# A graph-attention and expert network on one core: the first stage as a pipeline over chunks of x, in one program with the spread check and the attention stage

## The edit

The first stage becomes functions for each engine that are called at the head of the attention stage's program, with the spread check after them; the two program ends between the stages are gone. x comes in six chunks of 2 to 5 tiles, and statistics, root, scale, product and output of different chunks are interleaved; the per-tile loops are unrolled. Normalizing goes from VectorE to ScalarE; the output of the product goes from ScalarE to VectorE, which adds the bias there, and the product with the row of ones is gone. The tile bounds are counted: for each bound ScalarE takes the sign of (bound - dst) over all edges with a sum, 24 times 125 x 400, one product with ones sums over the partitions, and VectorE makes the table of starts from it; the per-tile comparisons on VectorE and one of the two reductions on GpSimd are gone. TensorE has 60 products of zeros at the start. The bias parts are split on 128 partitions and laid out by DMA. The first two edge windows are loaded before the flag is read. The exponential of a node's own edge moves into a branch that is not taken here.

```diff
+    XCHUNKS = ((0, 2), (2, 5), (5, 10), (10, 15), (15, 20), (20, 25))
+    ROOT_AT = (0, 0, 3, 8, 13, 18)
+    WARM, COUNTS_FIRST, STARTS_AT = 60, 12, NT - 1
+    BJ1, BJ = HID // 128, (HID + NX * C) // 128
...
+        def pool0(pool):
+            def iota(ap, pattern, cm):
...
+            chain = Chain(pool, p_chain)
+            pool.wait_ge(biases_in, 32)
+            for part in range(3):
+                chain(pool.tensor_copy(b_parts[:, part, :], b_in))
+                if part < 2:
+                    chain(pool.tensor_tensor(b_in, b_in, b_parts[:, part, :], ALU.subtract))
+            pool.memset(b1parts[:, :], 0.0)
+            chain(pool.memset(bdparts[:, :, :], 0.0))
...
+            pool.wait_ge(gm_ready, 1)
+            nc.gpsimd.partition_all_reduce(gall[:, :, :].rearrange("p a h -> p (a h)"),
+                                           gmax.rearrange("p a h -> p (a h)"), PT, RMAX).then_inc(gm_all, 1)
+            pool.wait_ge(far_known, 1)
...
+        def sync0(sp):
+            sp.dma_start(dsti[:, 0:EC], dst.rearrange("(p j) -> p j", p=PT)).then_inc(dst_in0, 16)
+            for i, (t0, t1) in enumerate(XCHUNKS):
+                sp.dma_start(X[:, t0:t1, :], x[t0 * PT:t1 * PT, :].rearrange("(t p) c -> p t c", p=PT))\
+                    .then_inc(x_in[i], 16)
+                if i == 0:
+                    sp.wait_ge(last_set, 1)
+                    with nc.allow_non_contiguous_dma(reason="one value a partition, once"):
+                        sp.dma_start(dsti[0:PT - 1, EC:EC + 1],
+                                     dst[EC:E].rearrange("(p j) -> p j", p=PT - 1)[:, 0:1]).then_inc(next_in, 16)
+            sp.dma_start(srci, src.rearrange("(p j) -> p j", p=PT)).then_inc(src_in0, 16)
+            sp.dma_start(src_pad[0:E], src).then_inc(padded, 16)
+            sp.dma_start(dst_pad[0:E], dst).then_inc(padded, 16)
+            sp.dma_start(src_pad[E:E + WIN], src[0:WIN]).then_inc(padded, 16)
...
+            table0_tiles = table0.rearrange("(t p) n -> t p n", p=PT)
+            for t in range(NT):
+                if t == NT - 2:
+                    sp.wait_ge(parts_out, 32)
...
-            @block.tensor
-            def _(pe):
-                pe.sem_inc(xT0_done, 2)
-                pe.sem_inc(xh_done, 2)
-                pe.wait_ge(bias_in, 16)
-                with pe.Fori(0, NT // UN) as i:
-                    for jj in range(UN + 1):
-                        if jj < UN:
-                            hold(pe, xn0, i * UN + (jj + 1))
-                            for k in range(KC):
-                                m = pe.transpose(ps[jj % 2][:, k * PT:(k + 1) * PT],
-                                                 xn[jj % 2][0:PT, k * 128:(k + 1) * 128], ident[0:PT, 0:PT])
-                            m.then_inc(xT0_done, 1)
-                        if jj == 0:
-                            continue
-                        j = jj - 1
-                        hold(pe, xT0_copied, i * UN + (j + 1))
-                        hold(pe, xh_copied, free_after(i, j))
-                        for k in range(KC):
-                            pe.matmul(ps[2 + j % 2][0:PT, 0:WA], xT[j % 2][:, k, 0:PT], W0[:, k, :],
-                                      start=(k == 0), stop=False)
-                        pe.matmul(ps[2 + j % 2][0:PT, 0:WA], ones_row[:, :], biasx[:, :], start=False,
-                                  stop=True).then_inc(xh_done, 1)
...
-                with v.Fori(0, NT // UN) as i:
-                    for jj in range(UN):
-                        t = i * UN + jj
-                        hold(v, xT0_done, free_after(i, jj))
-                        v.tensor_scalar(xn[jj % 2][0:PT, :], one(X, t), one(mvA[:, :, 0:1], t),
-                                        rstdA[:, bass.ds(t, 1)], ALU.subtract, ALU.mult).then_inc(xn0, 1)
-                        for side in range(2):
-                            m = v.scalar_tensor_tensor(seen0[:, side, :], dhi[:, :], iota_d[0:PT, bass.ds(t, 1)],
-                                                       ends_at[:, side, :], ALU.is_equal, ALU.mult)
-                        m.then_inc(seen_ready, 1)
-                        hold(v, seen_ready, t + 1)
-                        v.tensor_reduce(wmm[:, :, bass.ds(t, 1)].rearrange("p s a -> p (s a)"), seen0[:, :, :],
-                                        AX, ALU.max).then_inc(found_ready, 1)
-                        hold(v, found_ready, t + 1)
...
+                sp.wait_ge(xh_copied, t + 1)
+                sp.dma_start(table0_tiles[t, :, :], XH[:, t, 0:TW]).then_inc(t0_written, 16)
+            sp.wait_ge(tab0_ready, 1)
+            sp.wait_ge(padded, 96)
+            sp.wait_ge(b1_in, 96)
+            sp.wait_ge(weights_in, 16 * 13)
...
+            def count(t):
+                if t >= 3:
+                    act.wait_ge(counted, t - 2)
+                act.activation(signs[t % 2], dstf[:, 0:EC], ACT.Sign, bias=steps[:, t:t + 1], scale=-1.0,
+                               accum_out=below[:, t:t + 1]).then_inc(counted, 1)
+            act.wait_ge(dst_ready, 1)
+            for t in range(1, 1 + COUNTS_FIRST):
+                count(t)
+            counts = iter(range(1 + COUNTS_FIRST, NT))
+            chunk_of = {t0: i for i, (t0, t1) in enumerate(XCHUNKS)}
+            for k in range(NT + 1):
+                for i in range(len(XCHUNKS)):
+                    if ROOT_AT[i] == k:
+                        t0, t1 = XCHUNKS[i]
+                        act.wait_ge(var0, i + 1)
+                        act.activation(stdA[:, t0:t1], mvA[:, t0:t1, 1], ACT.Sqrt, bias=eps_ln[0:PT, :])\
+                            .then_inc(std0, 1)
+                if k in chunk_of:
+                    act.wait_ge(scale0, chunk_of[k] + 1)
+                if k < NT:
+                    if k >= 2:
+                        act.wait_ge(xT0_done, k - 1)
+                    act.activation(xn[k % 2][0:PT, :], X[:, k, :], ACT.Identity, bias=offA[:, k:k + 1],
+                                   scale=rstdA[:, k:k + 1]).then_inc(xn0, 1)
+                if k >= 1:
+                    j = k - 1
+                    act.wait_ge(xT0_done, j + 1)
+                    if j >= 2:
+                        act.wait_ge(xh_done, j - 1)
+                    act.activation(xT[j % 2][:, :, 0:PT], ps[j % 2][:, 0:KC * PT].rearrange("p (k n) -> p k n", k=KC),
+                                   ACT.Copy).then_inc(xT0_copied, 1)
+                if k >= ROOT_AT[-1]:
+                    for t in islice(counts, 2):
+                        count(t)
+            act.wait_ge(tab0_ready, 1)
...
+        def tensor0(pe):
+            pe.wait_ge(cleared, 1)
+            for n in range(WARM):
+                pe.matmul(ps[5][:, 0:128], zeros_b[:, :], zeros_b[:, :], start=True, stop=True)
+            for k in range(NT + 1):
+                if k == STARTS_AT:
+                    pe.wait_ge(counted, NT - 1)
+                    pe.wait_ge(order_ready, 1)
+                    pe.matmul(ps[4][:, 0:NT + 2], ones_m, below, start=True, stop=True).then_inc(starts_done, 1)
+                if k < NT:
+                    pe.wait_ge(xn0, k + 1)
+                    if k >= 2:
+                        pe.wait_ge(xT0_copied, k - 1)
+                    for c in range(KC):
+                        m = pe.transpose(ps[k % 2][:, c * PT:(c + 1) * PT], xn[k % 2][0:PT, c * 128:(c + 1) * 128],
+                                         ident[0:PT, 0:PT])
+                    m.then_inc(xT0_done, 1)
+                if k >= 1:
+                    j = k - 1
+                    if j == 0:
+                        pe.wait_ge(w0_ready, 1)
+                    pe.wait_ge(xT0_copied, j + 1)
+                    if j >= 2:
+                        pe.wait_ge(xh_copied, j - 1)
+                    for c in range(KC):
+                        m = pe.matmul(ps[2 + j % 2][0:PT, 0:WA], xT[j % 2][:, c, 0:PT], W0[:, c, :],
+                                      start=(c == 0), stop=(c == KC - 1))
+                    m.then_inc(xh_done, 1)
+            pe.wait_ge(weights_in, 16 * 13)
+            pe.transpose(ps[7][:, 0:128], bn_rows[0][:, :], ident[:, :])
+            pe.transpose(ps[7][:, 128:160], bn_rows[1][:, :], ident[0:32, 0:32]).then_inc(bnt_done, 1)
+            pe.wait_ge(b1_in, 96)
+            pe.wait_ge(xh_copied, NT)
+            pe.wait_ge(tab0_ready, 1)
...
+            v.wait_ge(s_const, 8)
+            chain(v.tensor_scalar(steps, steps, -0.5, None, ALU.add))
+            v.wait_ge(dst_in0, 16)
+            v.wait_ge(next_in, 16)
+            v.tensor_copy(dstf, dsti).then_inc(dst_ready, 1)
+            v.tensor_scalar(ident[:, :], iota_c[:, :], iota_p[:, :], None, ALU.is_equal).then_inc(id_ready, 1)
+            v.tensor_copy(iota_b[:, :], iota_c[:, :])
+            v.tensor_scalar(before[:, :], iota_c[:, :], iota_p[:, :], None, ALU.is_gt)
+            v.wait_ge(w0_in, 64)
+            for a in range(2):
+                for k in range(KC):
```

(211 more changed lines are left out.)

411 lines of the change are left out of this document (146 added, 265 removed).

## What the kernel has to compute

```python
edge_index = jnp.stack([src, dst])
x = x + gat(_layernorm(x), edge_index, W, att_src, att_dst, bias)
#   gat: xh = x @ W;  a_src, a_dst = per-head dots of xh with att_src, att_dst
#        logits = leaky_relu(a_src[src] + a_dst[dst]); softmax over the edges of dst
#        out = segment_sum(alpha * xh[src], dst) + bias
x = x + expert_ffn(_layernorm(x), ...)      # 8 experts, top 1
x = x + graph_conv(_layernorm(x), ...)
x = x + expert_mixture(_layernorm(x), ...)
```

## Baseline

| what | value |
|---|---|
| time, median of 3 runs | 1717.49 us (1714.68 to 1718.15) |
| profiled execution: its time, its span | 1717.92 us, 1716.1 us |
| granted TensorE clock, mean | 0.93 |
| busy: PE, PEld | 1430.2 us (83%), 1126.7 us (66%) |
| busy: DVE, ACT, POOL | 852.5 us (50%), 670.7 us (39%), 1020.9 us (59%) |
| stretch 0 to 60 us: PE, DVE, POOL busy | 0.65, 47.38, 37.41 us |
| stretch 60 to 150 us: PE, DVE, ACT busy | 85.84, 60.81, 18.41 us |

### Profiler output for the unedited kernel

The page is one execution under the profiler, slowest core; times in us unless marked ns, Lnnn a source line. Parts: engine busy times, 40 slices in busy tenths (PEclk is TensorE's granted clock), DMA queues, the critical chain, the costliest instruction groups (busy, mean ns, idle before and its releaser), DMA issues. The chain is left out here.

```text
span 1716.1 us, 22390 instructions
## 1 busy us (share of the span) xinstructions
PE 1430.2 (83%) x7226; PEld 1126.7 (66%) x7227; DVE 852.5 (50%) x2208; ACT 670.7 (39%) x1345; POOL 1020.9 (59%) x1006
## 2 busy tenths in 40 slices
PE   0596388888888888888789149999999999999997
PEld 0353366666666666667678128877888888888886
DVE  7864356656566775444545324445334434344221
ACT  0111144444444444444223115654544435444342
POOL 7100777777777777733556377767767666676200
PEclk9999988888888888889999659999999999999999
DMA  4010777776555555433775133333333332332100
GB/s 149 20 36 25 202 233 238 230 208 183 160 163 166 163 161 160 147 104 129 226 242 186 29 111 104 108 94 102 101 109 104 92 92 78 101 105 86 55 4 11
DMA packets 112474, 215.22 MB, mean 125 GB/s; under 512 B 34816, under 2 KB 72820, under 8 KB 112251
## 3 DMA queue, kind: packets, MB, share of 16 engines
q0 software_dynamic: 55296, 134.85, 27.2%
q1 hardware_dynamic: 56334, 77.50, 14.7%
q10 hardware_dynamic: 718, 1.32, 0.3%
HBM read 178.61 MB, written 37.34 MB: 126 GB/s over the span
## 5 line engine op out<-in xcount | busy, mean ns | idle before, releaser
L2253 POOL DMA_INDIRECT G<-table,src_all x425 | 444.0, 1045 | 198.9 <-issue 147.5
L851 POOL DMA_INDIRECT G<-table,src_all x425 | 409.6, 964 | 145.7 <-issue 124.3
L1048 PE MATMUL bank<-G,L 128*125 128x261 f32 x900 | 213.8, 388 | 9.7 <-DVE G L1234 9.7
L2286 ACT ACTIVATE h<-bank,bns 128x250 f32<-128x250 f32 (+1 forms) x240 | 112.6, 520 | 230.6 <-PE bank L2377 230.6
L2377 PE MATMUL bank<-xF,L 128*128 128x250 f32 (+1 forms) x960 | 193.8, 345 | 1.0 <-ACT h L2286 1.0
L1048 PEld LDWEIGHTS bank<-G,L 128*125 128x125 f32 x900 | 165.9, 189 | 43.2 <-DVE G L1234 11.3
L2399 PE MATMUL bank<-L,h 128*125 128x256 f32 x800 | 193.2, 380 | 0.0
L2388 PE MATMUL bank<-h,L 128*128 128x250 f32 (+1 forms) x960 | 192.4, 343 | 0.0
L2377 PEld LDWEIGHTS bank<-xF,L 128*128 128x128 f32 x960 | 163.1, 193 | 20.3 <-issue 3.7
L2495 DVE SCALAR_TENSOR_TENSOR ot<-bank,wgt,ot 125x256 f32<-125x256 f32 x200 | 89.2, 479 | 166.0 <-PE bank L2399 165.8
L2388 PEld LDWEIGHTS bank<-h,L 128*128 128x128 f32 x960 | 160.0, 192 | 15.0 <-issue 1.7
(11 more groups left out here) (296 smaller groups left out, 1920.7 us busy)
## 6 DMA issues: line engine op xcount, KB each, us to landing
G<-sorted_rows SPq DMA_DIRECT2D x32, 642.0 KB, 4.2
G<-table,src_all POOLq DMA_INDIRECT x850, 2.8
L<-dst SPq DMA_DIRECT2D x25, 531.2 KB
Wd<-in_L_ffn_Wd_dram SPq DMA_DIRECT2D x8, 1024.0 KB
sorted_rows<-L SPq DMA_DIRECT2D x9, 642.0 KB, 13.0
L<-in_L_ffn_W_dram SPq DMA_DIRECT2D x16, 256.0 KB
table<-Wd SPq DMA_DIRECT2D x25, 127.0 KB
G<-table SPq DMA_DIRECT2D x25, 127.0 KB
```

The costliest lines, as they stand in the source:

```text
L851: pool.indirect_dma_start(Gs[b][:, j, 0:TW], None, table0, bass.IndirectOffsetOnAxis(src_all[:, d, j:j + 1], 0))\
L1048: m = pe.matmul(acc[0:PT, 0:TW + 1], OHs[b][0:rows_of, j, PW:MW], Gs[b][0:rows_of, j, 0:TW + 1], start=(j == 0), stop=(j == ALL - 1))
L2253: pool.indirect_dma_start(rows_of(t, j), None, table1, bass.IndirectOffsetOnAxis(src_all[:, t, j:j + 1], 0))\
L2286: m = act.activation(h1[q % 2][:, k, 0:n], bank1[:, k * 2 * PT:k * 2 * PT + n], ACT.Relu, bias=bns[:, 1, e, k:k + 1], scale=bns[:, 0, e, k ...
```

## A guess before measuring

One chain through VectorE's head, TensorE's 25-tile loop and the tail was taken to bound the first 180 us; savings of 30 + 35 + 10 = 75 us, all on the path, gave 1642.5 us; predicted 1642, 80% range 1627 to 1658.

## Timing with the edit

Run time went down by 5.0%.

The changed kernel takes 1630.57 us (median of 4 runs, 1628.64 to 1635.54) against 1716.84 us (median of 4 runs of the kernel before, 1714.68 to 1718.15): ratio 0.9501, 95% interval 0.9486 to 0.9516, so 86 us less. The profiled execution took 1631.89 us, its span is 1630.1 us.

The account below looks back on a forecast made before the run.

Parts of the forecast that it names:

- head: Start to first transpose: statistics of five tiles instead of 25 before the first tile; 59.12 us to 29, 30 us saved.
- loop: 25 tiles at TensorE's pace: bias product's 1.2 us goes, about 2.4 us a tile, some 60 us instead of 95.6; 35 saved.
- tail: Logits to first mask product, 25.9 us: program ends, window arithmetic and wait for first windows leave; 10 us saved.
- ScalarE would stay hidden: In the loop: ScalarE's new load (normalize, copy, two counts late) stays below TensorE's 2.4 us a tile, hidden by the bank pair.
- the five steps of a tile one after the other and table reloads on ScalarE around each root: Slower case in the loop: about 4.9 us a tile, 122 in all, reloads some 15; about 1725 us; slower given 0.03.

## Review

### Why the prediction was right, and where its sum was off

1642 us was predicted and 1630.57 measured: the direction and the range (1627 to 1658) held, and each of the two large terms, an earlier first tile and a faster loop, was there. The sum of 75 us saved was put together from 30 (head, to the first tile), 35 (loop) and 10 (tail, from the logits on); the profiles give 33.9 + 54.2 + 0.3, less 2.4 behind. The total is only 11 us off because the loop gave 19 more than was reckoned and the tail 10 less: that nearness is in part luck.

**The loop, predicted 35 us, was the step mis-sized, by 19.** The prediction took TensorE's times from the old trace (from start to start 1.90 us for the product with W and 0.47 for the transposes) and only left out the 1.2 us of the bias product, so 2.4 us a tile. It missed that those durations belonged to the lower clock level, which the old profile hid: its column said a granted clock of 1.00 for the loop, with no change on record before 206.8 us. In the changed kernel the granted clock is 0.50 from 10.9 to 31.4 us and 1.00 from there to 68.9 us; the product with W falls from 1.97 to 1.05 us and a tile to 1.11 us. On the last tiles ScalarE sets the pace: with two counts a tile there it is 57.49 - 55.51 = 1.98 us from transpose to transpose, and TensorE waits for the normalizing. The prediction held that ScalarE would stay hidden; on these tiles, at the upper level, it does not. First transpose to logits takes 41.4 us instead of some 60.

**The largest single cause of the measured gain is that the bias product of one row left the loop, and with it the lower clock.** With that product alone put back the changed kernel took 1668.5 us, so 37.9 of the 86 us gained were lost again, with the granted clock at 0.50 through the whole loop although TensorE was busy 20.00 of 20.00 us, and 3.54 us a tile. With the same sum made by a product over 125 rows instead of one, same columns and count, the clock rose and the kernel took 1626.5 us. So the third product's own time is not what cost; its one-row form is what the lower level goes with. What in the chip ties the two together the runs don't show. The Trainium skill, page "TensorE: Matmul & The Clock Gate", section "What's actually happening", says that the array idles at 1.2 GHz and that activity releases it to 2.4 GHz. The changed kernel agrees, with its rise at 31.4 us, 6 us after its first tile; the loop with the one-row product does not: by the trace TensorE was busy throughout from 30 to 100 us without a rise, and there the measurement decides.

**The clock alone would have been worth little in the old kernel.** With nothing but the bias product made over 125 rows the kernel before took 1707.1 us, 10.4 less: VectorE's comparisons and normalizing then paced the loop at 3.28 us a tile, with TensorE waiting for VectorE. So the faster TensorE counts only together with the move of the search for the tile bounds and of the normalizing off VectorE. What that move gives by itself no run shows.

**The products of zeros at the start did nothing.** Without them the kernel took 1630.9 us. With them the clock rose at 4.1 us, and it fell back at 10.9, long before the first tile at 25.2.

**The head, predicted 30 us, gave 33.9.** The prediction reckoned with the statistics of five tiles instead of 25 ahead of the first product, and allowed for some slowing of VectorE beside GpSimd in the new kernel; how much of the old head was such slowing it did not see. In the old kernel VectorE's operations over 400 elements ran beside GpSimd's splitting of the biases and took 1.1 to 4.1 us; with the splitting delayed they took 0.36 to 0.58, and the first transpose came at 47.28 us instead of 59.12. The other 22 us, to 25.18, no run takes apart. By the rows most of them lie in the wait for all of x: with the splitting delayed the statistics of the last five tiles could start only at 41.16, after a wait for their transfer, while the changed kernel has the five tiles that it needs by 24.3 us. Its first tile waits for them and for ScalarE, whose twelve counts end at 20.97, ahead of the first roots. The Trainium skill, page "GPSIMD Engine Reference", section "Specifications", says that GpSimd shares its SBUF interfaces with VectorE and contends with some of its instructions; the trace agrees, with 2.28 us against 0.36 for one of them.

**The tail, predicted 10 us, gave 0.3 to the first gather, and 3.7 to the first mask product, the mark that the prediction used.** It held that the two program ends, the window arithmetic and the wait for the first windows would leave the path. VectorE's part of it did become shorter: from the copy of the logits to the first step behind the flag it takes 4.5 us instead of 10.7. The wait for the first windows stayed, and it is SyncE that sets it. SyncE first issues x, the edge lists and the weights, reaches the table's rows only at 46.74 us and is still issuing them at 73.2, by then 6 to 9 us after their tiles are ready; the bias parts stand between these rows, SyncE waits 4.6 us for them and loads the first windows at 78.88. With that wait and the one for the weights taken out the first gather came at 81.75 instead of 85.20 us, 0.8 of this from an earlier first tile. With the product over 125 rows in the loop the logits came 4.2 us later and the first gather 1.1 earlier, and without the products of zeros the logits came 1.7 earlier and the first gather 0.6 later: in these two and in the changed kernel the first gather comes 38.4 to 38.6 us after SyncE's first table row. Whether the 26.4 us that the rows take to issue are the drain of the table or SyncE's own work was not taken apart. When the loop is slow the saving is there: with the one-row product put back, logits to first gather takes 8.0 us, 10.9 less than the old kernel's 18.9.

**What was argued against it, the five steps of a tile one after the other and table reloads on ScalarE around each root (about 1725 us), did not occur:** the first tiles follow each other at 2.2 us at the lower level and at 1.11 us at the upper, and the roots stood in the loop without a reload; the one extra load, 1.28 us at 20.98, lies before the first root. By the forecast's own terms that course would have given about 1719 us (1717.5 - 30 + 26.4 + 15 - 10), not 1725, so it would hardly have been slower than before the change.

### What to carry to other kernels

Before a duration of TensorE is carried into a forecast, find out at which clock level it was measured: compare the same kind of product elsewhere in the trace, and don't trust a granted clock of 1.00 ahead of the first change on record. A bias added by a product with a single row of ones can cost far more than its own time (here 37.9 us for 25 tiles, where TensorE set the pace); add it on the engine that empties PSUM, or make it a product over all rows, and test that by itself. When a stage gets much faster, follow what it hands over (here the table's rows and the queue behind them) before the gain of the next stretch is added to the sum.

### What the runs showed of the hardware that was not expected

- With a one-row fp32 product after every two full ones in the loop the granted clock stayed at 0.50 from 10.2 to 157.0 us, though by the trace TensorE was busy without a gap from 30 to 100 us; with 125 rows in the same place it rose at 30.7 us. The one-row product was not cheaper for its one row: 1.24 us, against 1.09 for the 125-row one at the lower level.
- In the old kernel with the 125-row product the level changed back and forth while TensorE waited for VectorE in most tiles (up at 66.4, down at 80.1, up at 86.9, down at 97.1 us); at the lower level the product with W took 1.97 us again.
- A count on ScalarE (sign over 400 elements with a sum) is two records, about 0.61 and 0.19 us, and starts every 0.61 us.
- Issuing one of the 25 transfers of the table's rows took SyncE 1.04 us as the middle value in the changed kernel, where they stood ready one behind the other, and 0.25 us with the one-row product put back, where the slow loop handed them over one by one.
